# Gate and up weights of an expert tile as two transfers with a semaphore each

## The edit

The transfer of a tile's weights is cut in two at column KT * H: first the gate weights, then the up weights with the biases of layer 0. Each has a semaphore for each buffer of the ring, `s_ring` and the new `s_ring_up`. SyncE issues the gate transfer of tile n once the gate products of tile n - 4 are made, and the up transfer under the conditions of the old single one. TensorE waits for the up transfer ahead of the up products. In layer 0 VectorE waits for it too, since the gate's bias comes with it. The index of the expert is loaded ahead of the waits instead of behind them.

```diff
--- before.py
+++ after.py
@@ -1685,7 +1685,7 @@
                 if clipped:
                     s_least, s_upb, s_clip, s_gates, s_gt, s_gfm, s_db, s_dbadd = (
                         sem(f"{tag}_{n}", st) for n in ("least", "upb", "clip", "gates", "gt", "gfm", "db", "dbadd"))
-                s_ring = [sem(f"{tag}_ring{u}", st) for u in range(RING)]
+                s_ring, s_ring_up = ([sem(f"{tag}_{n}{u}", st) for u in range(RING)] for n in ("ring", "ringup"))
                 s_x = [sem(f"{tag}_x{u}", st) for u in range(ROWS)]
                 s_y = [sem(f"{tag}_y{u}", st) for u in range(YS)]
                 s_back = [sem(f"{tag}_back{t}", st) for t in range(TILES)]
@@ -1713,6 +1713,16 @@
                                 .then_inc(s_dw, 16)
                         sp.wait_ge(s_expert, 1)
                         for n in range(NT):
+                            e = sp.value_load(tile_e[n:n + 1, 0:1], min_val=0, max_val=E - 1)
+                            if n >= RING:
+
+                                sp.wait_ge(s_gate, S + n - RING + 1)
+                            elif n == 2:
+
+                                sp.wait_ge(s_x[1], 16)
+                            sp.dma_start(ring[:, n % RING, 0:KT * H],
+                                         a[w_in][bass.ds(e + first, 1), :, 0:KT * H].rearrange("e p n -> p (e n)"))\
+                                .then_inc(s_ring[n % RING], 16)
                             if n >= RING:
 
                                 if clipped:
@@ -1720,13 +1730,9 @@
                                     sp.wait_ge(s_upb, MT * (n - RING + 1))
                                 else:
                                     sp.wait_ge(s_up, S + n - RING + 1)
-                            elif n == 2:
-
-                                sp.wait_ge(s_x[1], 16)
-                            e = sp.value_load(tile_e[n:n + 1, 0:1], min_val=0, max_val=E - 1)
-                            sp.dma_start(ring[:, n % RING, :],
-                                         a[w_in][bass.ds(e + first, 1), :, 0:width].rearrange("e p n -> p (e n)"))\
-                                .then_inc(s_ring[n % RING], 16)
+                            sp.dma_start(ring[:, n % RING, KT * H:width],
+                                         a[w_in][bass.ds(e + first, 1), :, KT * H:width].rearrange("e p n -> p (e n)"))\
+                                .then_inc(s_ring_up[n % RING], 16)
                         bring_back(sp, range(0, TILES, 2))
                         if then is not None:
                             then(sp)
@@ -1854,6 +1860,8 @@
                                 w_n, x_n = ring[:, r % RING, :], xg_fm[:, r % 2, :, :]
                             if r < NT:
                                 for which, s_made in ((0, s_gate), (1, s_up)):
+                                    if which and r >= 0:
+                                        pe.wait_ge(s_ring_up[r % RING], 16 * (r // RING + 1))
                                     if n >= 1:
 
                                         if clipped:
@@ -2168,6 +2176,7 @@
                         for n in range(NT):
                             if clipped:
                                 dve.wait_ge(s_gate, n + 1)
+                                dve.wait_ge(s_ring_up[n % RING], 16 * (n // RING + 1))
                                 if n >= 2:
 
                                     dve.wait_ge(s_hid, n - 1)
```

## The computation

```python
def _L0_ffn_ref(hidden_states, router_weight, router_bias, gate_up_proj, gate_up_bias, down_proj, down_bias):
    ...
    gu = jnp.einsum('bsh,ehn->bsen', hidden_states, gate_up_proj) + gate_up_bias
    gate = jnp.minimum(gu[..., :inter], LIMIT)
    up = jnp.clip(gu[..., inter:], -LIMIT, LIMIT)
    glu = gate * jax.nn.sigmoid(gate * ALPHA)
    activated = (up + 1.0) * glu
    down = jnp.einsum('bsek,ekh->bseh', activated, down_proj) + down_bias
```

## Baseline

| quantity | value |
|---|---|
| time, median of 3 runs (lowest to highest) | 825.93 us (825.07 to 831.23) |
| profiled execution: its own time, its span | 825.42 us, 823.6 us |
| busy, whole span | PE 88%, DVE 47%, POOL 39%, ACT 29% |
| layer 0 tiles, 172 to 240 us: PE busy; DMA busy share; moved | 68.00 of 68.00 us; 0.88; 260 GB/s |
| layer 1 tiles, 350 to 405 us: PE busy; DMA busy share; moved | 55.00 of 55.00 us; 0.74; 227 GB/s |
| granted TensorE clock in both stretches | 1.00 |

### One profiled run, no edit

How to read it: one execution, slowest core, us unless ns; L and a number is a source line. 1 busy time by engine, 2 the same in 40 slices (tenths; PEclk the granted TensorE clock), 3 DMA queues, 4 the chain that set the end, 5 groups by cost and what they waited for, 6 DMA issues and landing times. The chain is left out here.

```text
span 823.6 us, 16048 instructions
## 1 busy us (share of the span) xinstructions
PE 723.7 (88%) x5796; PEld 641.5 (78%) x5796; DVE 389.3 (47%) x1087; ACT 239.1 (29%) x630; POOL 323.1 (39%) x386
## 2 busy tenths in 40 slices
PE   7897798899998888799986798798999868889997
PEld 5675687889997677799974686577899745689997
DVE  3756966655542565311131865684531337542211
ACT  1132311456663141122211421152244125211120
POOL 2345541456662131344222524521365278244211
PEclk9997996999999997799999799897999998979999
DMA  9403004779894641877424101200386721066603
GB/s 366 183 14 47 4 2 140 271 239 285 267 281 138 207 148 46 317 241 235 144 79 97 18 2 34 28 3 28 97 295 209 281 52 14 5 261 241 235 18 104
DMA packets 79201, 116.91 MB, mean 142 GB/s; under 512 B 44566, under 2 KB 58071, under 8 KB 77207
## 3 DMA queue, kind: packets, MB, share of 16 engines
q1 hardware_dynamic: 66741, 88.46, 34.0%
q0 software_dynamic: 7968, 20.20, 8.0%
q10 hardware_dynamic: 4418, 7.25, 2.4%
HBM read 99.29 MB, written 16.60 MB: 141 GB/s over the span
## 5 line engine op out<-in xcount | busy, mean ns | idle before, releaser
L280 PE MATMUL ps<-const_sb 128*128 128x128 f32 x748 | 105.9, 304 | 5.5 <-DMA const_sb<-in_consts 4.6
L280 PEld LDWEIGHTS ps<-const_sb 128*128 128x128 f32 x748 | 100.7, 217 | 7.0 <-DMA const_sb<-in_consts 4.6
L1866 PE MATMUL ps<-l0e_xg_fm,l0e_ring 128*128 128x128 f32 x544 | 71.6, 275 | 0.6 <-ACT l0e_xg_fm L1933 0.6
L1866 PEld LDWEIGHTS ps<-l0e_xg_fm,l0e_ring 128*128 128x128 f32 x544 | 68.3, 192 | 2.6 <-issue 0.8
L952 PE MATMUL ps<-x_fm,w_sb 128*128 128x296 f32 x208 | 54.5, 414 | 4.5 <-PEq L237 4.2
L308 POOL TENSOR_TENSOR norm_r<-norm_ve,const_sb 128x2 f32<-128x2 f32 (+1 forms) x27 | 19.5, 724 | 91.8 <-DVE norm_ve L301 67.6
L952 PEld LDWEIGHTS ps<-x_fm,w_sb 128*128 128x128 f32 x208 | 39.1, 190 | 17.4 <-issue 6.0
L1866 PE MATMUL ps<-l1e_xg_fm,l1e_ring 128*128 128x128 f32 (+1 forms) x408 | 52.0, 279 | 0.6 <-ACT l1e_xg_fm L1933 0.6
L1866 PEld LDWEIGHTS ps<-l1e_xg_fm,l1e_ring 128*128 128x128 f32 (+1 forms) x408 | 49.5, 187 | 1.6 <-issue 0.8
L1772 POOL DMA_INDIRECT l0e_y_scratch<-l0e_y_tm,l0e_rows_u x34 | 34.0, 999 | 31.3 <-ACT l0e_y_tm L1980 31.3
L412 ACT ACTIVATE x_fm<-ps 128x256 f32<-128x256 f32 x35 | 12.8, 383 | 110.2 <-PE ps L389 110.0
(11 more groups left out here) (502 smaller groups left out, 1605.4 us busy)
## 6 DMA issues: line engine op xcount, KB each, us to landing
l0e_ring<-in_l_experts SPq DMA_DIRECT2D x34, 514.0 KB, 5.0
l1e_ring<-in_l_experts SPq DMA_DIRECT2D x17, 704.0 KB, 4.9
l2e_ring<-in_l_experts SPq DMA_DIRECT2D x16, 512.0 KB, 5.4
expert_w<-in_l_experts SPq DMA_DIRECT2D x4, 2048.0 KB, 9.3
l_more_w<-in_l_experts SPq DMA_DIRECT2D x4, 2048.0 KB, 8.2
l0e_down_w<-in_l_experts SPq DMA_DIRECT2D x1, 4096.0 KB, 16.5
l1e_down_w<-in_l_experts SPq DMA_DIRECT2D x1, 3072.0 KB, 13.1
w_sb<-in_weights SPq DMA_DIRECT2D x2, 1032.0 KB, 6.6
```

The lines of the kernel that those rows point to most:

```text
L280: pe.matmul(ps[:, bank, 0:P], ident, ident, start=True, stop=True)
L1866: mm = pe.matmul(ps[0:widths[m], which, m * P:(m + 1) * P], w_n[:, c:c + widths[m]], x_n[:, k, :], start=(k == 0), stop=(k == KT - 1))
```

## Measured

Change in run time: +0.76%.

| | median of all timed runs | ratio to before (95% interval) |
|---|---|---|
| before | 826.45 us | |
| changed | 832.42 us | 1.0076 (1.0056 to 1.0095) |

The account below looks back on a forecast made before the run. TensorE was taken to set the time where the change acts. From 825.9 us, 0.4 us gained at stage starts was subtracted and added waits counted as nothing, giving 825.5 us, 8 times in 10 between 822.5 and 829.5.

Parts of the forecast that it names:

- A tile is bound by TensorE: Layer 0 tiles: TensorE sets the time, 2.87 us a tile, busy through both tile stretches; no later tile waits for weights.
- The split gains 0.4 us at the starts of the stages: Stage starts: of 1.1 us of weight waits, 0.4 us counted as gained, since the gate half may land first.
- The 0.9 us taken for layer 2: Start of layer 2's stage: TensorE's wait for weights, put at 0.9 us, beside 0.2 us in layer 0.
- An earlier refill gains nothing: Later tiles: transfers land 5.0 us after issue, three tiles of lead are about 8.6 us, so no wait to remove.
- Waits already met leave no hole between the groups of products and so count as nothing: Between product groups: 67 more waits on TensorE and 34 on VectorE, counted as nothing because met waits leave no hole.
- The strongest way to a slower kernel: Weight DMA queue, 88% busy in layer 0: weights a fifth longer, 0.3 us more 34 times, about 836 us; slower by over 1%: 0.08.
- The argument against it: DMA queues: gather and scatter moves 20.20 MB in 8.0%, weights 88.46 MB in 34.0%, nearly the same rate despite 1 KB rows.
- The range: Whole kernel: 8 times in 10 between 822.5 and 829.5 us; within 1%: 0.89.

## Afterwards

### Why the prediction was wrong

**The main cause.** At the end of each layer's experts GpSimd scatters the last tile's rows to memory, and when all have landed they are read back and TensorE sums them. The change adds 65 instructions, waits, to TensorE's program. They cost nothing in the tiles, but they move TensorE's own instruction fetches, packets of 16384 bytes on the DMA engines, until one starts 1.1 to 1.7 us after the instruction of the last scatter of layer 1, of layer 2 and of layer 3. There it takes 1.0 to 1.8 us and holds up 3 of that scatter's 48 packets, which the whole stage waits for: from last scatter to read-back 4.66, 3.68 and 3.44 us in the changed kernel, 2.49, 2.40 and 2.36 us before. With one transfer as before and only the waits and semaphores added the kernel took 833.6 us; with two transfers on one semaphore, and so none of the further waits, 826.7 us; with the full change and enough further waits to move the fetches on by a whole packet, 256 instructions in all, 827.6 us, against 826.4 to 827.1 us for the kernel before beside them.

The Trainium skill, "Runtime: NRT & Kernel Launch", section "Instruction fetch mechanics", says that each sequencer fetches its program through a DMA queue of its own in 16 KiB blocks of 256 instructions, and that the cost of crossing a block is "mostly hidden". The traces agree on the size of the block, and the run moved on by 256 instructions agrees on the period. Hidden it was for TensorE, and not for the scatter beside it. The Trainium skill, "DMA: Bandwidth & Descriptors", section "Queues, rings and completion order", says that a DMA engine takes turns between its queues packet by packet. That would make a scatter packet on that engine wait for all of a 16384-byte packet; the first of the three late packets starts within 0.02 us of its end, and they end 0.4 to 0.7 us after it, which agrees.

**Where the 6 us are.** Means of four traces whose fetches miss the last scatters of layers 1 to 3 (two of the kernel before, the run on one semaphore, the run with 256 further instructions) and four whose fetches hit them (two of the changed kernel, the run with the gate transfer held back, the run with the waits alone), in us:

| | fetches miss | fetches hit |
|---|---|---|
| wait for the read-back, layer 0 | 2.4 | 2.7 |
| wait for the read-back, layer 1 | 0.65 | 2.75 |
| wait for the read-back, layer 2 | 0.3 | 1.65 |
| wait for the read-back, layer 3 | 1.9 | 3.0 |
| layer 1, first hidden values to layer 2's first values | 89.3 | 93.3 |
| of it at the lower granted clock | 0.9 | 5.1 |
| layer 2, first tile's rows to layer 3's first values | 70.45 | 70.43 |
| layer 3, first output rows to the end | 72.65 | 75.01 |
| of it at the lower granted clock | 0.0 | 2.6 |

The waits are 4.9 us of it. Layer 1 and layer 3 lose 4.0 and 2.4 us (the stretches not in the table differ by -0.8 to +0.7 us), more than their waits. The rest goes with the granted clock: behind the pause it fell to its lower level (half of 2.4 GHz) in layer 1 in all four traces with a hit and in one of four without, in layer 3 in three of four and in none. That the longer pause brings it down is inferred from this count. These are the stretches of layer 1's tail (us, busy time of the engines, PEclk, DMA share, GB/s), from the last scatter to the first sum and from there to layer 2's first values, before the change and after it:

```profile
417.17:423.19 6.02, 5.56 (x50) 5.39 (x50) 0.00 (x0) 0.00 (x0) 0.97 (x1) 1.00 0.46 147
423.19:438.80 15.61, 12.38 (x50) 9.51 (x51) 6.54 (x23) 1.81 (x5) 2.21 (x4) 0.89 0.12 39
```

```profile
425.99:434.12 8.13, 5.55 (x50) 5.39 (x50) 0.00 (x0) 0.00 (x0) 0.97 (x1) 1.00 0.38 109
434.12:451.20 17.08, 14.04 (x50) 10.63 (x51) 6.64 (x23) 1.81 (x5) 2.20 (x4) 0.80 0.11 35
```

2.1 us more to the first sum, and 1.5 us more behind it at a granted clock of 0.80 instead of 0.89. Layer 2 came out even although its wait grew by 1.4 us: its traces with the fetch beside the scatter had less half-clock time (0 against 2.6 us), and three of them have two transfers with a semaphore each, which saves 0.4 to 0.8 us at its start (below). How these two share the credit was not tried.

**Point by point.**

- A tile is bound by TensorE, and past the first tiles of a stage none waits for its weights: right, 2.860 us a tile of layer 0 in every trace.
- The split gains 0.4 us at the starts of the stages, where the gate half may land first: about right in size, though the wait was misread. The 0.9 us taken for layer 2 are one pause ahead of its third tile counted twice, 0.66 us for the weight load and 0.26 us for the matmul. In the two traces of the kernel before, the third tile's gate products start 2.18 and 2.54 us after the start of the second tile's up products, with two transfers awaited together 2.47 us, with one transfer and the waits alone 2.05 us, and in all four traces with two transfers and a semaphore each 1.76 us. So the split gained 0.4 to 0.8 us there, too little to be resolved in the time.
- An earlier refill gains nothing: right. With the gate transfer held back to the old moment the kernel took 832.3 us, the same as the full change.
- Waits already met leave no hole between the groups of products and so count as nothing: this is the step that failed. The first half is true, even for 256 more instructions. The conclusion isn't, for an instruction also takes room in the program, and 65 of them moved the fetches by a quarter of the 256 that a packet holds. The term was counted as 0 and measured 6 us.
- The strongest way to a slower kernel is the queue of the weights, if half-length rows cost more for each byte, at 836 us: it did not happen. The packet records have 220 ns on average for one row of 4112 bytes of layer 0, and 99 and 103 ns for packets of the lengths of its halves. The argument against it did not hold either: the gather and scatter queue was said to keep the same rate with rows of 1 KB, but 4,800 of its 5,312 packets with rows have 4096 bytes. So this step came out right by luck. Its price was too high as well: engines busy 0.88 of the time would be asked for 0.88 * 1.2 = 1.06 of it, which is about 0.16 us more for a tile of 2.87 us and not 0.3. It was a DMA queue after all, but that of the instructions.
- The range: the weight queue was the only way to a slower kernel that was named, and the length of TensorE's program had no term, so 832.4 us lay above the upper end of 829.5 us.

### What to carry to other kernels

An edit that adds or removes instructions on an engine with a long unrolled program also moves its instruction fetches; when a small change costs or gives under 1% and the tiles it touches take the same time, compare the waits at stage ends in code that wasn't touched, and look at the instruction queue's packets there. The exposed places are short, urgent transfers that something waits for in full, such as a last scatter ahead of its read-back. Before such an edit is judged, run it once with the program length put back (waits already met are free here) so that its own worth is seen apart from its place.

### What the runs showed of the hardware

- A fetch of 16384 bytes of TensorE's program took 0.88 to 2.2 us as one packet, median 1.0 to 1.1 us, 48 or 49 times in a run. The queue is taken for TensorE's because 255 to 256 of its instructions lie between two packets on average in every trace.
- TensorE's waits that are already met took no time: 256 further instructions in the tiles, 2.860 us a tile as before.
- The same scatter of 128 rows landed 2.05 us after the start of its instruction in one program and 4.14 us after it in another, 2.05 and 4.15 us in a second trace of each.
- Halving a row cost the DMA engines nothing: packets of 2048 and 2064 bytes took 99 and 103 ns on average, one of 4112 bytes 220 ns, and the packets of the weight queue took 34.0% of 823.6 us before and 33.4% of 839.0 us after the change, 280 us both times.
